# A two-layer graph transformer: residual of the feature attention summed in PSUM and normed from there, pooling by matmul, a variance derived from the one before, and changed orders

## The diff under test

In the stage between the performer and `sp_q` there are five alterations. (a) `X` goes into the bank of `per_o` by a product with the identity, ahead of the turning of the heads; statistics and norm read the bank, and ScalarE copies the sum back to `X`. (b) The token sums for the router are products of `XN` with a column of ones. (c) The variance of the second norm is worked out from that of the first. (d) `xT3` is turned ahead of the router's logits, and ScalarE shifts both halves of it ahead of rounding `sp_q`. (e) The graph output is added to `X` tile by tile, between the divisions. Elsewhere: `per_o` is rounded and subtracted earlier and `per_v` changes places with `graph`; the first input norm runs ahead of the gate's maximum and of the first target table; the weight quarters that ScalarE rounds behind the heads of an attention move to later heads.

```diff
-WEIGHTS = (... "ffn_o", "graph", "per_v", "per_k", ...
+WEIGHTS = (... "ffn_o", "per_v", "graph", "per_k", ...
-        + ... by_half("per.num") + both("per.oT", "per_o")
-        + both("r1.xT") + ["r1.hid", "r1.out"] + both("xT3", "sp_q", "sp_k") + ["sp_v.0"]
+        + ... by_half("per.num") + ["per_o.0", "per.oT.0", "per_o.1", "per.oT.1"]
+        + ["r1.sum"] + both("xT3") + ["r1.hid", "r1.out"] + both("sp_q", "sp_k") + ["sp_v.0"]
-QUARTERS_BEHIND = [[0], [1], [2], [3], [4], [5], [], [6, 7]]
+QUARTERS_BEHIND = [[], [0], [], [1], [2], [3], [4], [5, 6, 7]]
 # TensorE
-            keep_warm(14)
+            keep_warm(9)
             turn_tile("xT0", XN, LN_IN0, 0)
 ...
             linear_products("per", qphi_p, 4)
-            heads_to_features("per")
-            for t in range(NT):
-                per_token("per_o", OT, t, "per.oT")
-            keep_warm(10)
-            turn_tile("r1.xT", XN, LN_X3, 0)
-            keep_warm(2)
-            turn_tile("r1.xT", XN, LN_X3, 1)
-            keep_warm(4)
+            pss = []
+            for t in range(NT):
+                pe.wait_ge(x_graph, t + 1)
+                pss.append(take(f"per_o.{t}"))
+                mm(pss[t][:, :], ident[:, :], X[:, t, :], start=True, stop=False)
+                turn_heads("per", t)
+            for t in range(NT):
+                high_out(pe, f"per.oT.{t}")
+                with_high(pss[t], "per_o", OT, t, begin=False)
+                stored(pe, f"per.oT.{t}")
+                with_low(pss[t], "per_o", OT, t)
+            keep_warm(8)
+            sums = take("r1.sum")
+            for t in range(NT):
+                pe.wait_ge(ln_out, 2 * LN_X3 + t + 1)
+                for c in range(DC):
+                    last = mm(sums[:, c:c + 1], XN[:, t, token(c)], V[:, 0, 0, P:P + 1], start=t == c == 0, ...)
+                if t == 0:
+                    keep_warm(2)
+            last.then_inc(full_of("r1.sum"), 1)
+            turned = [take(f"xT3.{j}") for j in range(2)]
+            turn_chunks("xT3", turned, ZN, LN_Z, 0)
             router_hidden(1)
-            keep_warm(2)
+            turn_chunks("xT3", turned, ZN, LN_Z, 1)
             router_logits(1)
-            keep_warm(4)
-            two_chunks("xT3", ZN, LN_Z)
             keep_warm(8)
             routed_halves("sp_q", XT, ...)
 # VectorE, start
-            filled(dve, "iota")
-            target_hots(0)
+            for t in range(NT):
+                dve.wait_ge(x_loaded[t], 16)
+                ln_stats(LN_IN0, t, X)
             filled(dve, "gateT")
 ...
-            for t in range(NT):
-                dve.wait_ge(x_loaded[t], 16)
-                ln_stats(LN_IN0, t, X)
 ...
             weight_low("mix_v")
+            filled(dve, "iota")
+            target_hots(0)
             target_hots(1)
 # VectorE, behind the performer
-            for t in range(NT):
-                stored(dve, f"g.out.{t}")
-                last = v.tensor_tensor(X[:, t, :], X[:, t, :], graph_out[:, t, :], ALU.add)
-            link(last)
-            linear_out("per")
+            add_graph(0)
+            linear_out("per", 0)
+            add_graph(1)
+            linear_out("per", 1)
 ...
-                add_to_x(f"per_o.{t}")
-                ln_stats(LN_X3, t, X)
+                filled(dve, f"per_o.{t}")
+                ln_stats(LN_X3, t, bank(f"per_o.{t}")...)
+            def normed_variance(t):
+                link(v.tensor_scalar(ve[:, t:t + 1], mv[:, t, 1:2], rstd[:, t:t + 1], rstd[:, t:t + 1], ALU.mult, ALU.mult))
+                v.tensor_scalar(ve[:, t:t + 1], ve[:, t:t + 1], EPS, None, ALU.add).then_inc(ln_var, 1)
             for t in range(NT):
-                ln_apply(LN_X3, t, X, XN)
-            for t in range(NT):
-                job = f"r1.xT.{t}"
-                pool_tile(job).then_inc(read_of(job), 1)
-                stored(dve, job)
-            pooled()
-            for t in range(NT):
-                ln_stats(LN_Z, t, XN)
-            ln_apply(LN_Z, 0, XN, ZN)
-            route(1, K1, 2)
-            scale_shift("xT3.1", xsf, 1, "ns_w", "ns_b").then_inc(full_form, 1)
+                ln_apply(LN_X3, t, bank(f"per_o.{t}")..., XN)
+                normed_variance(t)
+            for t in range(NT):
+                dve.wait_ge(ln_rstd, 2 * LN_Z + t + 1)
+                v.tensor_scalar(ZN[:, t, :], XN[:, t, :], rstd[:, t:t + 1], None, ALU.mult).then_inc(ln_out, 1)
+            route(1, K1, 2, lambda: scale_shift("xT3.1", xsf, 1, "ns_w", "ns_b").then_inc(full_form, 1))
 # ScalarE
+            weight_high("per_o")          # now behind the copies of g.msg
 ...
-            weight_high("per_o")          # was behind g.out
             turned_high("per.oT", OT)
+            for t in range(NT):
+                act.wait_ge(ln_out, 2 * LN_X3 + t + 1)
+                s.copy(X[:, t, :], bank(f"per_o.{t}")[:, :]).then_inc(read_of(f"per_o.{t}"), 1)
+            filled(act, "r1.sum")
+            s.copy(pool_c[:, :], bank("r1.sum")[:, 0:DC]).then_inc(read_of("r1.sum"), 1)
 ...
-                if j == 0:
-                    act.wait_ge(route_ready, 2)
-                    choice = s.value_load(ridx[0:1, 2:3], min_val=0, max_val=K1 - 1)
-                    weight_high("sp_q", range(2), choice)
-            weight_high("sp_q", range(2, DC), choice)
+            act.wait_ge(route_ready, 2)
+            weight_high("sp_q", choice=s.value_load(ridx[0:1, 2:3], min_val=0, max_val=K1 - 1))
 # GpSimd
-            for w in ("per_k", "per_q"):
+            for w in ("per_k", "per_q", "per_o"):
                 weight_low(w)
             rsqrt(LN_GRAPH)
 ...
-            pool.wait_ge(phi_ready, 8)
-            weight_low("per_o")
             rsqrt(LN_X3)
```

More of the change, by code:

```diff
@@ L58 @@
 ROWS = 4
-WEIGHTS = (["mix_v", "mix_k", "mix_q", "gnn", "mix_p", "ffn_q", "ffn_k", "ffn_v", "ffn_o", "graph",
-            "per_v", "per_k", "per_q", "per_o", "sp_q", "sp_k", "sp_v", "tm_q", "tm_k", "tm_v",
+WEIGHTS = (["mix_v", "mix_k", "mix_q", "gnn", "mix_p", "ffn_q", "ffn_k", "ffn_v", "ffn_o", "per_v",
+            "graph", "per_k", "per_q", "per_o", "sp_q", "sp_k", "sp_v", "tm_q", "tm_k", "tm_v",
             "sp_o", "cr_q", "tm_o", "cr_k", "cr_v", "cr_o"]
@@ L120 @@
         + ["g.zT"] + both("per.kf", "per.kn", "per.qf", "per.qn")
-        + both("per.kv", "g.out") + by_half("per.num") + both("per.oT", "per_o")
-        + both("r1.xT") + ["r1.hid", "r1.out"] + both("xT3", "sp_q", "sp_k") + ["sp_v.0"]
+        + both("per.kv", "g.out") + by_half("per.num") + ["per_o.0", "per.oT.0", "per_o.1", "per.oT.1"]
+        + ["r1.sum"] + both("xT3") + ["r1.hid", "r1.out"] + both("sp_q", "sp_k") + ["sp_v.0"]
         + attention_jobs("sp") + ["tm_k.1"] + ["tm_v.0"] + attention_jobs("tm")
@@ L345, in build @@
         ln_var, ln_rstd, ln_out = sem("ln_var"), sem("ln_rstd"), sem("ln_out")
+        x_graph = sem("x_graph")
         biases_added, graph_bias = sem("biases_added"), sem("graph_bias")
@@ L555, in three, with with_high @@
                 return mm(out, lhs[1], rhs[0], start=False, stop=last)
-            def with_high(ps, w, src, t):
+            def with_high(ps, w, src, t, begin=True):
                 for c in range(DC):
@@ L563, in with_high @@
                     for i, part in enumerate(parts(quarter(w, c))):
-                        mm(ps[:, :], src[0][:, c, token(t)], part, start=c == i == 0, stop=False)
+                        mm(ps[:, :], src[0][:, c, token(t)], part, start=begin and c == i == 0, stop=False)
             def with_low(ps, w, src, t):
@@ L708, in fresh_features, with turn_chunks @@
                     features_with_low(pss[j], w, src, j, (2, 3)).then_inc(full_of(jobs[j]), 1)
+            def turn_chunks(prefix, pss, src, n, t):
+                pe.wait_ge(ln_out, 2 * n + t + 1)
+                for j in range(2):
+                    for f in range(2):
+                        at = f * N + t * P
+                        last = transpose(pss[j][:, at:at + P], src[:, t, token(2 * j + f)], ident[:, :])
+                    if t == NT - 1:
+                        last.then_inc(full_of(f"{prefix}.{j}"), 1)
             def two_chunks(prefix, src, n):
@@ L713, in two_chunks @@
                 for t in range(NT):
[L714 to L720, removed]
+                    turn_chunks(prefix, pss, src, n, t)
             def graph_w(at, n):
@@ L790, in linear_products, with turn_heads @@
                     last.then_inc(full_of(f"{name}.num.{n}"), 1)
+            def turn_heads(name, t):
+                ps = take(f"{name}.oT.{t}")
+                for i in range(2):
+                    stored(pe, f"{name}.num.{2 * t + i}")
+                for c in range(DC):
+                    last = transpose(ps[:, token(c)], O[:, t, token(c)], ident[:, :])
+                last.then_inc(full_of(f"{name}.oT.{t}"), 1)
             def heads_to_features(name):
                 for t in range(NT):
[L795 to L800, removed]
+                    turn_heads(name, t)
```

(92 more changed lines are left out.)

## What the kernel has to compute

```python
h = layernorm(x)                         # eps 1e-5, no scale
x = x + graph(h)                         # message passing, "g." and "graph"
x = x + performer(h) @ Wo                # "per": Q, K, V, exp features; Wo is per_o
xn = layernorm(x)                        # LN_X3
hid = gelu(mean(xn, tokens) @ w1 + b1)   # router "r1"
idx = argmax of two softmaxes over 4 of (hid @ w2 + b2)
z = layernorm(xn)                        # LN_Z, with two sets of scale and shift:
xs = z * norm_s_w + norm_s_b             # input of the spatial expert idx[0]  (sp_q, sp_k, sp_v)
xt = z * norm_t_w + norm_t_b             # input of the temporal expert idx[1] (tm_q, tm_k, tm_v)
out = x + xn + cross(...) + mlp(...)     # x and xn are used again at the end
```

## The kernel as it stood

| what | value |
|---|---|
| median time | 346.5 us |
| profiled execution, its own time | 345.06 us |
| its span | 343.3 us |
| TensorE busy | 322.8 us (94%) |
| VectorE busy | 234.0 us (68%) |
| ScalarE busy | 194.5 us (57%) |
| GpSimd busy | 198.0 us (58%) |
| granted TensorE clock, mean | 0.999 of full speed |

### Profiler output for the unedited kernel

The page is one execution under the profiler, slowest core; times in us unless marked ns, Lnnn a source line. Parts: engine busy times, 40 slices in busy tenths (PEclk is TensorE's granted clock), DMA queues, the critical chain, the costliest instruction groups (busy, mean ns, idle before and its releaser), DMA issues. The chain is left out here.

```text
span 343.3 us, 6498 instructions
## 1 busy us (share of the span) xinstructions
PE 322.8 (94%) x2245; PEld 275.7 (80%) x2245; DVE 234.0 (68%) x429; ACT 194.5 (57%) x461; POOL 198.0 (58%) x172
## 2 busy tenths in 40 slices
PE   7999989899999999997989889999999998999996
PEld 7879867699666899975879668878799767899884
DVE  4999997649686604485799684255528788899700
ACT  3898869447992530454177992387436873475300
POOL 4898740146990660305256997299176981779900
PEclk9999999999999999999999999999999999999999
DMA  7970470049994170000039997035133551000000
GB/s 247 344 276 1 138 240 2 0 124 317 390 310 118 50 184 14 0 2 31 0 124 285 387 373 251 30 131 188 49 115 102 196 191 45 32 2 1 2 31 31
DMA packets 25842, 45.93 MB, mean 134 GB/s; under 512 B 3794, under 2 KB 3794, under 8 KB 25810
## 3 DMA queue, kind: packets, MB, share of 16 engines
q1 hardware_dynamic: 25522, 45.47, 39.8%
q10 hardware_dynamic: 288, 0.05, 0.1%
HBM read 44.99 MB, written 0.52 MB: 133 GB/s over the span
## 5 line engine op out<-in xcount | busy, mean ns | idle before, releaser
L2015 POOL TENSOR_TENSOR wl<-wraw,wh 128x512 fp32r<-128x512 f32 x123 | 167.5, 1361 | 53.9 <-ACT wh L1727 41.9
L1727 ACT CAST wh<-wraw 128x512 fp32r<-128x512 f32 (+1 forms) x136 | 78.1, 623 | 15.4 <-PE bank L568 4.7
L577 PE MATMUL bank<-XT,wh 128*128 128x256 f32 x208 | 51.4, 285 | 1.7 <-DVE Q L1369 0.7
L577 PE MATMUL bank<-XT,wl 128*128 128x256 f32 x208 | 50.9, 283 | 0.0
L577 PEld LDWEIGHTS bank<-XT,wh 128*128 128x128 f32 x208 | 39.8, 191 | 3.2 <-issue 1.4
L577 PEld LDWEIGHTS bank<-XT,wl 128*128 128x128 f32 x208 | 39.8, 191 | 0.0
L2005 POOL TENSOR_TENSOR rstd<-ve,half 128x1 f32<-128x1 f32 x14 | 8.5, 606 | 46.2 <-DVE ve L1158 43.7
L1786 ACT ACTIVATE PR<-bank,nmax 128x256 f32<-128x256 f32 (+1 forms) x64 | 29.2, 468 | 4.9 <-DVE nmax L1336 2.7
L584 PE MATMUL bank<-XT,wh 128*128 128x256 f32 x208 | 28.7, 283 | 0.0
L1345 DVE COPY PT<-bank 128x512 f32<-128x512 f32 (+1 forms) x32 | 19.7, 647 | 10.5 <-PE bank L862 10.5
L584 PEld LDWEIGHTS bank<-XT,wh 128*128 128x128 f32 x208 | 26.6, 192 | 0.0
(11 more groups left out here) (303 smaller groups left out, 715.8 us busy)
## 6 DMA issues: line engine op xcount, KB each, us to landing
wraw<-in_weights SPq DMA_DIRECT2D x88, 256.0 KB, 4.8
wraw<-in_sp_w SPq DMA_DIRECT2D x28, 256.0 KB, 5.1
wraw<-in_ffn_w SPq DMA_DIRECT2D x24, 256.0 KB, 6.2
wraw<-in_tm_w SPq DMA_DIRECT2D x16, 256.0 KB, 7.4
rslot<-in_rows SPq DMA_DIRECT2D x9, 256.0 KB, 5.0
X<-in_x SPq DMA_DIRECT2D x2, 256.0 KB, 3.2
router_w<-in_routers SPq DMA_DIRECT2D x1, 512.0 KB
out<-ZN SPq DMA_DIRECT2D x2, 256.0 KB, 2.0
```

Source lines behind the costliest of these rows:

```text
L577: mm(ps[:, f * N:(f + 1) * N], part[:, token(2 * (j % 2) + f)], src[0][:, c, :], start=begin, stop=False, skip_group_check=True)
L1727: s.copy(parts(k)[0], raw(k, choice)).then_inc(high_done, 1)
L2015: g.tensor_tensor(lo, raw(k, choice), hi.bitcast(F32), ALU.subtract).then_inc(low_done[0], 1)
```

## Forecast, written ahead of the run

The prediction took TensorE (94% busy) to bound the kernel, so only removed waits of it, or fillers standing for one, count. Its terms, -1.2, -1.4, -1.0 and -0.6 us, sum to -4.2 us: 342.3 us, range 339.8 to 344.8.

## Measured

New time over old: 0.9855, so faster.

The changed kernel takes 341.88 us (median of 4 runs, 341.41 to 342.48) against 346.99 us (4 runs, 346.25 to 347.53): ratio 0.9855, 95% interval 0.9827 to 0.9883. One part of the change was not in the diff above: in the spatial attention VectorE scales the temporal queries ahead of the last pair's turned probabilities instead of behind them, and in the temporal attention ScalarE rounds the spatial result ahead of the last weight quarters.

What follows compares the result with a forecast made beforehand.

Steps and rivals of the forecast that it cites:

- The start: At the first norm: the first target table, 1.22 us on VectorE, leaves its path, so the first products come sooner: -1.2 us.
- The wait behind the performer: At per_o: its low parts, made earlier, no longer keep TensorE waiting; its products end near 162.8 instead of 164.25: -1.4 us.
- The danger that was named: GpSimd makes per_o's lows before the graph norm's root, about 2 us later there; TensorE stalls: 348.5 us; chance of slower 0.04.
- The router's stage: Performer to sp_q: choice some 0.6 us sooner relative to per_o's end; GpSimd's four low parts still end the stage: -1.0 us.
- The attentions: In the attentions: rounding moved to later heads removes part of TensorE's 2.5 us of waits for probabilities: -0.6 us.

## Afterwards

### Why the total was right and three of its four terms were not

The main cause of the gain is not the stage that the change is named for but orders of work elsewhere. With the orders inside the attentions put back (which weight quarters ScalarE rounds behind which heads, when VectorE scales the temporal queries, when ScalarE rounds the spatial result) the kernel took 344.99 us, 3.1 us more than with them, and its trace shows 2.4 us of lag arising inside the spatial and the cross attention. With per_o's early rounding put back, and `graph` and `per_v` exchanged again, it took 344.25 us, 2.4 us more. With the new arithmetic between the performer and the choice put back it took 342.13 us, and with the old start 341.71 us, both within the scatter of the changed kernel's 341.88 us. That the forecast of 342.3 us came out was luck: three of its terms were too large or too small, and their errors offset each other.

**The start, forecast as -1.2 us: wrong.** The prediction held that the earlier first norm moves the first products and with them everything. It moves them, by 1.18 us, until TensorE needs the key-value sums, which VectorE copies. VectorE had only got the postponed table to do later and copied them at 43.4 us instead of 43.6; TensorE's wait grew from 0.84 to 1.71 us. A job moved off one path was still on the next one.

**The wait behind the performer, forecast as -1.4 us: right in mechanism.** The low parts of per_o had run at 154.5 us with TensorE waiting; made at 133.5 us they cost no wait, and per_o ends 1.17 us sooner. The forecast of per_o's start, 157.3 us, was measured as 157.36. With the early rounding put back, and with it the exchange of `graph` and `per_v`, the kernel lost 2.4 us; its trace shows 1.3 us of lag growing at per_o and 1.4 us in the first attention before it, and which of the two exchanges causes the second stays open. The danger that was named, GpSimd making these low parts ahead of the graph norm's root, did occur (the root ran at 138.94 instead of 136.69 us) but its result was there before TensorE came for it.

**The router's stage, forecast as -1.0 us: wrong at its last step.** The choice came 0.5 us sooner relative to per_o's end, forecast 0.6, and the low parts of sp_q ended 1.92 us sooner than before, 0.75 us of it gained since per_o's end. But the prediction took these low parts for the end of the stage. The end is the start of the scores, which need the split keys, which ScalarE makes only after rounding spatial and temporal weights whose loads are issued on the choice. Counted from per_o's end, the changed kernel's choice came 0.50 us sooner than with the old arithmetic put back, but its scores started 0.53 us later: in between ScalarE waited 5.3 us for these loads, with the old arithmetic 1.8 us. In the time 0.25 us is left. That the loads take the gain is read from one execution of each and isn't shown: kernels with the same new stage waited between 2.5 and 5.9 us there, and no run took the loads away.

The fall of the granted clock to half (1.2 GHz) in that stage looked like a second place for the loss. With the one-column products widened to 128 columns a profiled execution kept 1.00 there and took 342.01 us all the same: it led the changed kernel's by 0.86 us ahead of the stage and by 0.74 us behind it, so the higher clock gave nothing. The profiled execution with the old start, whose products have one column, kept 1.00 as well and led by 0.71 us ahead of the stage and behind it. Where the fall came sooner it did cost: with the orders inside the attentions put back the clock was 0.50 from 168.0 us, the hidden layer took 1.71 instead of 0.99 us, and the choice came 1.24 us later. The Trainium skill ("TensorE: Matmul & The Clock Gate", part 1) says that the throttled clock is the default state, which activity releases; the trace agrees so far as the engine had done little but those products, turns and fillers ahead of the fall, and the stretch at 0.61 followed them; but in the execution with the old start the same products were followed by 1.00, so they alone do not decide it.

**The attentions, forecast as -0.6 us: right in direction, a fifth of its size.** TensorE waited 2.5 us for ScalarE's probabilities, and the forecast took a quarter of that for gain. In the changed kernel these waits are gone from the list; with the orders put back, 2.7 us return. In the spatial and cross attentions they were paid out, together with the wait for the scaled temporal queries, which the forecast left out: with these alone put back behind the last pair of heads the kernel took 343.08 us, 1.2 us more. In the first attention 1 us was given back within 5 us, where VectorE's copy of the inverted sums, begun 1.09 us sooner, took 1.41 instead of 0.43 us beside a low part on GpSimd and ended 0.10 us sooner.

### What to carry to other kernels

Follow a gain to the next place where the bounding engine needs something from another one, and ask what times that: a shorter chain to a choice may be worth no more than the loads that the choice starts allow. Side work on a helper engine (here weight rounding between the exponentials) belongs where the bounding engine has other work, and a list of that engine's waits prices such a move better than the operations it saves. Where one change holds several parts, put each back alone before crediting the one it is named for.

### What was not expected of the hardware

- From the choice to the scores the profiled executions differ by more than the changed stage could bring. With the old stage it took 18.90 us, with 1.8 us of DMA waits of ScalarE between 176 and 192 us, and in the kernel before 18.97 us with 3.5 us. Six kernels have the new stage: 18.05 us with the old start (2.5 us of waits), 19.01 us with per_o's early rounding put back (4.5), 19.38 us with the orders inside the attentions put back (5.0), 19.88 us with the widened products (5.3), 19.93 us in the changed kernel (5.3) and 20.39 us with the temporal queries put back (5.9). DMA was busy 0.91 of the time from 176 to 191 us with the old stage and in the changed kernel alike.
- Two of VectorE's differences of two SBUF tiles, 128x512, took 1.28 us together in the changed kernel while GpSimd stood still (at 181.79), and two took 1.74 and 1.76 us while GpSimd made low parts (at 185.8 and 187.5). The Trainium skill ("SBUF — State Buffer", Who interferes with whom) says that a VectorE instruction with two SBUF inputs contends with a GpSimd instruction that reads SBUF; the trace agrees with that: the longer ones take 1.1 us more, and a low part on GpSimd takes 1.35 us in the mean. The copy of inverted sums (0.43 us, and 1.34 or 1.41 us where it began beside a low part) shows the like, and it stood on TensorE's path.
- The eight passes of the hidden layer took 0.99 us with one column and 1.13 us with 128, so widening products that each load their own weights cost almost nothing. At half clock, in the kernel with the orders inside the attentions put back, the one-column passes took 1.71 us.
